# Wide attention: values, weights P, y and Wo in three fp16 parts, and VectorE's low parts one slot later

## The chip, the cores and the metric

The kernel runs on one core of a Trainium2 chip. The metric is the device time of one launch in microseconds: 2677.01 us is the median of three runs of the kernel before (2673.93 to 2681.13). The engines are TensorE (PE, with its weight loads shown as PEld), VectorE (DVE), ScalarE (ACT), GpSimd (POOL) and SyncE (SP, which only issues DMAs here).

## What is computed

The program is four transformer layers in one launch, each an attention and a feed-forward part, on x of 16 batches, 112 rows and 256 columns. Only the attention of the third layer is changed. It has 16 heads of 64, takes its keys and values from a context of 375 rows, and has a mask:

```python
qh = heads_split(q @ Wq); kh = heads_split(k @ Wk); vh = heads_split(v @ Wv)
dots = jnp.einsum('bhid,bhjd->bhij', qh, kh) * scale
dots = jnp.where(mask[:, None, :, :], mask_value, dots)
attn = jax.nn.softmax(dots, axis=-1)
out = jnp.einsum('bhij,bhjd->bhid', attn, vh)
out = out.transpose(0, 2, 1, 3).reshape(b, n, h * d)
out = out @ Wo + bo
```

Here q is the layer norm of x, k and v are the context, and the result is added to x.

## The kernel before, in words

The wide attention works on pairs of heads, 8 pairs in each of 16 batches, so 128 pairs. A loop over slots s drives every engine. Each engine has its own program, written out in this loop, and semaphores tie the programs together. An instruction waits in order, so whatever stands behind a waiting instruction on its engine waits too.

In slot s, TensorE makes the scores of pair s (`score`, L507, six fp16 matmuls into two PSUM banks), transposes the weights P of pair s-2 (`turn`, L517, six fp32 transposes), multiplies the transposed P of pair s-3 by the values (`weigh`, L532) and then does the projections that `units_at(s)` lists (`project`): a key block k in nearly every slot (L474), a value block v (L488) in six of eight, a query block q (L481) in every fourth slot of most, and the output product `out` (L494) once a batch. The k, q and v projections and the scores are fp32 products made of three fp16 matmuls each: high by low, low by high, high by high (`PARTS`). `weigh` and `out` are plain fp32 products. In the profile an fp32 matmul of these two stands as two instructions, so `weigh` has 12 a slot and `out` 16 a batch. The two heads of a pair write to the two column halves of the array in `weigh` (64 columns of weights each).

A projection goes into one of two PSUM banks in turn (`p_bank[n % 2]` for the n-th unit), and `project` waits until the unit before the last one has been emptied. For k and q, ScalarE writes the high fp16 part (`evacuate`, L351 and L355) and DVE then the low part, the product less the high part (`low`, L427 and L431). For v, ScalarE copies it out in fp32 (L360), and that alone frees the bank. For `out`, DVE adds it to x (L436).

DVE's order in a slot is: the two score reads of pair s with mask and minimum (`least_of`, L407), the reciprocal for pair s-1 (`invert`, L412), two copies of the transposed P of pair s-2 (`take_PT`, L419), and the low parts of this slot's units; in three slots (5, 37, 69) also the low part of the next group of x (`low_x`, L396). ScalarE's order is: the two exponentials of pair s (L340), every fourth slot the copy of half of y (`take_y`, L366), this slot's units, and in slots 5, 37, 69 the high part of x (L333). GpSimd scales P by the reciprocal (L302).

Slots of a batch by place: with 8b for the first pair of batch b, slots 8b+1, 8b+4, 8b+5 and 8b+7 have k and v; 8b+2 has k, v and, in the first twelve batches, q (in three of them k, q, v); 8b+6 has v, k and, in the first twelve batches, q; 8b has k; 8b+3 has the output product of the batch before, then k. The last batch has fewer.

Of the kernel before, what the change touches and what calls it, by code (L numbers as in the profile page):

```python
# [23 lines left out]
HI, LO = 0, 1  # L24
# [39 lines left out]
def chunked(w):  # L64

    return w.rearrange("(c p) m -> p c m", p=128)
# [105 lines left out]
def wide_attention_phase(nc, tag, X, XT, ident, ctxT, Wq, Wk, Wv, Wo, bo, mask):  # L172
# [3 lines left out]
    INNER = H * HD  # L176
    TURN, WEIGH = 2, 3
    NPAIR = B * NP
    FIRST, LAST = -3, NPAIR + WEIGH + 1
    V_AT = {-3: (0, 0), -1: (1, 0), 1: (2, 0), 2: (0, 1), 4: (1, 1), 6: (2, 1)}  # L180

    def units_at(s):

        found = []
        for b in range(B):
            t = s - NP * b
            found += [("k", b, t + 3)] if 0 <= t + 3 < C else []
            if b == 0:
                found += [("q", 0, t + 3)] if 0 <= t + 3 < C else []
            elif b % GT == 0:  # L190
                found += [("q", b // GT, (t + 26) // 4)] if -26 <= t <= 2 and (t + 26) % 4 == 0 else []
            found += [("v", b, V_AT[t])] if t in V_AT else []
            found += [("out", b, 0)] if t == NP + WEIGH else []
        return found

    steps = range(FIRST, LAST + 1)
    order = [unit for s in steps for unit in units_at(s)]
    number = {unit: n for n, unit in enumerate(order)}
    keys = {unit: n for n, unit in enumerate(u for u in order if u[0] == "k")}
    queries = {unit: n for n, unit in enumerate(u for u in order if u[0] == "q")}  # L200

    with ExitStack() as st:
# [5 lines left out]
        wo = m.sb("wo", [128, C, D])  # L208
# [4 lines left out]
        q16 = m.sb("q16", [128, 2, 2, C, GW], F16)  # L213
        mask_raw = m.sb("mask_raw", [S, 2, SK], mask.dtype)
        mask_add = m.sb("mask_add", [S, 2, SK])
        staged = {"k": v[:, :, 0, :], "q": v[:, :, 1, :], "v": v[:, :, 2, :]}

        wk_in, w_in, rest_in = m.sem("wk_in"), m.sem("w_in"), m.sem("rest_in")
# [7 lines left out]
        mask_made, scored, least_done, exp_done = (m.sem(n) for n in ("mask_made", "scored", "least", "exp_done"))  # L226
        inverted, P_done, turned, PT_done = (m.sem(n) for n in ("inverted", "P_done", "turned", "PT_done"))
        weighed, y_done, biased = (m.sem(n) for n in ("weighed", "y_done", "biased"))

        def load_context(sp, b):  # L230
            sp.dma_start(kc[:, b % 2, :, :], ctxT[b].rearrange("(c p) s -> p c s", p=128)).then_inc(kc_in[b % 2], 16)
# [4 lines left out]
        def fetch(sp):  # L236
            sp.dma_start(staged["k"], chunked(Wk)).then_inc(wk_in, 16)
            load_context(sp, 0)
            sp.dma_start(staged["q"], chunked(Wq)).then_inc(w_in, 16)
            sp.dma_start(staged["v"], chunked(Wv)).then_inc(w_in, 16)  # L240
            load_context(sp, 1)
            for b in range(2):
                load_mask(sp, b)
            sp.dma_start(wo[:, :, :], chunked(Wo)).then_inc(rest_in, 16)
# [14 lines left out]
        PT = m.sb("PT", [KP, 2, 2, KT * S])  # L259
# [3 lines left out]
        yT = m.sb("yT", [128, 2, C, S])  # L263
# [9 lines left out]
        with nc.Block() as block:  # L273
# [49 lines left out]
            def _(act):  # L323
# [19 lines left out]
                def evacuate(unit):  # L343
                    kind, b, c = unit
                    n = number[unit]
                    act.wait_ge(projected, n + 1)
                    src = p_bank[n % 2]
                    if kind == "k":
                        if b >= 1:
                            act.wait_ge(scored, NP * (b - 1) + c + 1)  # L350
                        act.mul(k16[:, HI, c, :], src[:, 0:SK], 1.0 / WS).then_inc(k_hi, 1)  # L351
                    elif kind == "q":
                        if b >= 2:
                            act.wait_ge(scored, NP * (GT * (b - 1) - 1) + c + 1)
                        act.mul(q16[:, b % 2, HI, c, :], src[:, 0:GW], -float(HD) ** -0.5 / WS).then_inc(q_hi, 1)  # L355
                    elif kind == "v":
                        j, w = c
                        if b >= 2:
                            act.wait_ge(weighed, NP * (b - 1))
                        act.mul(v[0:KP, b % 2, j, w * 512:(w + 1) * 512], src[0:KP, 0:512], 1.0 / WS).then_inc(emptied[n % 2], 1)  # L360

                def take_y(b, hf):
                    act.wait_ge(weighed, NP * b + 4 * hf + 4)
                    if b >= 2 and hf == 0:
                        act.wait_ge(projected, number["out", b - 2, 0] + 1)
                    act.copy(yT[:, b % 2, 4 * hf:4 * hf + 4, :],  # L366
                             y_bank[hf][:, 0:4 * S].rearrange("p (n s) -> p n s", s=S)).then_inc(y_done, 1)

                high_context(0)
                act.wait_ge(w_in, 32)  # L370
# [4 lines left out]
                for s in steps:  # L375
                    if 0 <= s < NPAIR:
                        exponentiate(s)
                    p = s - WEIGH - 1
                    if p >= 0 and p % 4 == 3:
                        take_y(p // NP, p % NP // 4)  # L380
                    for unit in units_at(s):
                        if unit[0] != "out":
                            evacuate(unit)
                    for b in range(2, B):
                        t = s - NP * b
                        if t == -9:
                            high_context(b)
                    for g in range(1, G):
                        if s == 32 * (g - 1) + 5:
                            high_x(g)  # L390

            @block.vector
            def _(dve):
# [20 lines left out]
                def take_PT(p):  # L414
                    for r in range(2):
                        dve.wait_ge(turned, 2 * p + r + 1)
                        if p >= 2:
                            dve.wait_ge(weighed, p - 1)
                        dve.tensor_copy(PT[:, p % 2, r, :], t_bank[0:KP, r, 0:KT * S]).then_inc(PT_done, 1)  # L419

                def low(unit):
                    kind, b, c = unit
# [2 lines left out]
                    if kind == "k":  # L425
                        dve.wait_ge(k_hi, keys[unit] + 1)
                        dve.scalar_tensor_tensor(k16[:, LO, c, :], src[:, 0:SK], 1.0 / WS, k16[:, HI, c, :], ALU.mult,  # L427
                                                 ALU.subtract).then_inc(emptied[n % 2], 1)
                    elif kind == "q":
                        dve.wait_ge(q_hi, queries[unit] + 1)  # L430
                        dve.scalar_tensor_tensor(q16[:, b % 2, LO, c, :], src[:, 0:GW], -float(HD) ** -0.5 / WS,  # L431
                                                 q16[:, b % 2, HI, c, :], ALU.mult, ALU.subtract).then_inc(emptied[n % 2], 1)
                    elif kind == "out":
                        dve.wait_ge(projected, n + 1)
                        dve.wait_ge(biased, b + 1)
                        dve.tensor_tensor(X[:, b, :], src[0:S, 0:D], X[:, b, :], ALU.add).then_inc(emptied[n % 2], 1)  # L436
# [25 lines left out]
            def _(pe):  # L462
                def project(unit):
# [57 lines left out]
                def weigh(p):  # L521
# [15 lines left out]
                pe.wait_ge(rest_in, 32)  # L537
                for s in steps:
                    if 0 <= s < NPAIR:
                        score(s)  # L540
# [2191 lines left out]
```

## Time and profile before

| | us |
|---|---|
| Median of three runs | 2677.01 |
| The profiled run | 2686.12 |
| Its span, first to last instruction | 2684.2 |
| PE busy in the span | 2262.7 |
| DVE busy | 1483.1 |
| ACT busy | 1281.2 |
| POOL busy | 954.4 |
| First key projection of the wide attention, from the span's start | 1320.4 |
| Its first score | 1337.9 |
| Its last step of DVE | 1987.8 |

The changed stage is a quarter of the span. The span's shares are a mean over eight stages with different limits, so they tell little of this stage; the rows further down are from the stage itself, or from stages that do the same kind of product. Times of rows count from the span's start.

### The profile page before, as it was taken

Reading aid. Unit: us, or ns where it says so; the run is one execution under the profiler, and the core shown is the slowest. Engines: PE = TensorE matmul, PEld = TensorE weight load, DVE = VectorE, ACT = ScalarE, POOL = GpSimd, SP = SyncE. Lnnn points to the kernel's source line nnn. Section 1 sums busy time; section 2 is a strip of 40 time slices with the busy share of each in tenths; the row PEclk is TensorE's granted clock in tenths of the full one; section 3 lists DMA queues with packets and bytes.
Section 4 is the critical chain, followed back from the end, with each engine's and each line's share of the span. In section 5 each row is a group of like instructions: output and inputs, shape, how many; then the busy total and the mean of one; then the engine's idle time right before and its main releaser. Section 6 shows DMA issues by size and latency. Waiting matters only on the chain. (4 is left out here: it accounts for less than half of the span.)

```text
span 2684.2 us, 60296 instructions
## 1 busy us (share of the span) xinstructions
PE 2262.7 (84%) x23000; PEld 1484.9 (55%) x23000; DVE 1483.1 (55%) x3516; ACT 1281.2 (48%) x2643; POOL 954.4 (36%) x1066
## 2 busy tenths in 40 slices
PE   4898589689999999858599999999974993899746
PEld 2555345367777777636356666666652541566523
DVE  3666482476666656456655555555555544555463
ACT  2555463265555555434355445445453542555543
POOL 3443132154445444313323233233323732333043
PEclk7898689899999999969799999999987995999868
DMA  5553271310000000010200000000023215333033
GB/s 112 107 111 81 76 235 37 106 31 14 14 14 8 14 14 2 2 32 1 90 8 13 8 13 14 8 13 8 1 79 98 68 59 121 75 76 72 19 113 109
DMA packets 118570, 139.43 MB, mean 52 GB/s; under 512 B 15072, under 2 KB 107184, under 8 KB 118288
## 3 DMA queue, kind: packets, MB, share of 16 engines
q1 hardware_dynamic: 110900, 115.39, 16.6%
q0 software_dynamic: 7392, 20.19, 2.4%
q8 instruction: 192, 3.15, 0.5%
q14 instruction: 86, 0.70, 0.1%
HBM read 93.25 MB, written 17.47 MB: 41 GB/s over the span
## 5 line engine op out<-in xcount | busy, mean ns | idle before, releaser
L850 DVE TENSOR_REDUCE a_mx<-a_pair 112x2 f32<-112x750 f32 x256 | 234.4, 934 | 203.7 <-PE a_pair L919 203.6
L302 POOL TENSOR_SCALAR a_P<-a_P,a_inv 112x375 f32<-112x375 f32 x256 | 148.4, 593 | 454.8 <-DVE a_inv L412 454.8
L1160 POOL TENSOR_TENSOR a_kp<-a_kp 125x512 f16<-125x512 f32 x192 | 217.6, 1158 | 259.2 <-ACT a_kp L1251 259.2
L786 ACT ACTIVATE a_PT<-a_pair 125x672 f32<-125x672 f32 x256 | 186.4, 731 | 101.1 <-PE a_pair L931 99.4
L340 ACT ACTIVATE a_P<-a_masked,a_least 112x375 f32<-112x375 f32 x256 | 153.5, 601 | 100.6 <-DVE a_least L407 100.6
L407 DVE CUSTOM_DVE_ANT_0 a_masked<-a_s,a_mask_add 112x375 f32<-112x375 f32 x256 | 129.6, 544 | 59.5 <-PE a_s L507 59.5
L427 DVE SCALAR_TENSOR_TENSOR a_k<-a_p,a_k 128x375 f16<-128x375 f32 x128 | 70.4, 550 | 152.9 <-ACT a_k L351 152.9
L474 PE MATMUL a_p<-a_kc,a_wk 128*128 128x375 f16 x768 | 147.0, 327 | 4.9 <-POOL a_kc L296 4.1
L1251 ACT CAST a_kp<-a_kp 125x512 f16<-125x512 f32 x192 | 110.4, 617 | 76.3 <-DVE a_kp L1313 76.3
L1393 PE MATMUL a_p<-a_kc,a_wk 128*128 128x375 f16 x768 | 142.2, 326 | 5.4 <-POOL a_kc L1152 5.4
L1294 DVE SCALAR_TENSOR_TENSOR a_k<-a_p,a_k 128x375 f16<-128x375 f32 x128 | 69.3, 547 | 139.0 <-ACT a_k L1207 138.9
L488 PE MATMUL a_p<-a_wv,a_kc 128*125 128x512 f16 x576 | 142.4, 383 | 2.6 <-DVE a_k L427 2.5
L1393 PE MATMUL a_p<-a_wv,a_kc 128*125 128x512 f16 x576 | 141.0, 385 | 0.0
L2322 PE MATMUL f_hb<-w_w1h,f_x 128*128 x588 | 136.1, 370 | 0.0
L2406 ACT ACTIVATE all_XT<-f_hb 128x512 f32<-128x512 f32 (+1 forms) x98 | 53.2, 549 | 160.1 <-PE f_hb L2322 124.2
L1313 DVE TENSOR_SCALAR a_kp<-a_p 125x512 f32<-125x512 f32 x192 | 122.7, 680 | 8.2 <-PE a_p L1424 8.2
L351 ACT ACTIVATE a_k<-a_p 128x375 f16<-128x375 f32 x128 | 61.8, 483 | 124.7 <-PE a_p L474 124.7
L517 PE MATMUL a_t<-all_ident,a_P 112*125 112x112 f32 x768 | 116.3, 287 | 0.3 <-POOL a_P L302 0.3
L419 DVE COPY a_PT<-a_t 125x336 f32<-125x336 f32 x256 | 115.4, 492 | 1.2 <-PE a_t L517 1.1
L931 PE MATMUL a_pair<-a_q,a_k 50*125 50x112 f16 (+1 forms) x1536 | 93.2, 229 | 25.6 <-DVE a_mx L850 17.5
L517 PEld LDWEIGHTS a_t<-all_ident,a_P 112*125 112x125 f32 x768 | 93.4, 188 | 36.0 <-issue 34.9
L970 PE MATMUL a_p<-a_kc,a_wk 128*128 128x375 f16 x384 | 89.5, 379 | 25.9 <-POOL a_kc L755 10.8
(415 smaller groups left out, 5170.4 us busy)
## 6 DMA issues: line engine op xcount, KB each, us to landing
a_kc<-in_ctxT SPq DMA_DIRECT2D x64, 375.0 KB, 3.6
a_k<-a_k_parts SPq DMA_DIRECT2D x192, 93.8 KB
w_stage<-in_L_ffn_W SPq DMA_DIRECT2D x32, 512.0 KB
w_stage<-in_L_ffn_ew SPq DMA_DIRECT2D x16, 512.0 KB, 7.0
w_stage<-expert_rows SPq DMA_DIRECT2D x16, 448.0 KB, 7.5
a_v_in_sb<-in_ctx SPq DMA_DIRECT2D x16, 375.0 KB
a_q<-a_q_parts SPq DMA_DIRECT2D x48, 112.0 KB, 3.6
w_stage<-in_L_ffn_W SPq DMA_DIRECT2D x16, 256.0 KB, 4.0
```

The source lines that it names most:

```text
L302: pool.tensor_scalar(P[:, p % 4, r, :], P[:, p % 4, r, :], inv[:, p % 4, r:r + 1], 1.0, ALU.mult, ALU.mult).then_inc(P_done, 1)
L340: act.activation(P[:, p % 4, r, :], masked[:, p % 2, r, :], ACT.Exp, bias=least[:, p % 4, r:r + 1], scale=-1.0, accum_out=total[:, p % 4, ...
L407: dve.tensor_tensor_reduce(masked[:, p % 2, r, :], s_bank[0:S, r, 0:SK], mask_add[:, b % 2, :], 1.0, 3e38, ALU.add, ALU.min, least[:, p % ...
L474: mm = pe.matmul(out[:, 0:SK], wk16[:, z, j, c * 128:(c + 1) * 128], kc16[:, b % 2, x, j, :], start=i == j == 0, stop=(i, j) == (2, DC - 1))
L488: mm = pe.matmul(out[0:KP, 0:512], kc16[:, b % 2, x, j, jk * KP:(jk + 1) * KP], wv16[:, z, j, w * 512:(w + 1) * 512], start=i == j == 0, s ...
L517: mm = pe.transpose(t_bank[0:KP, r, j * S:(j + 1) * S], P[:, p % 4, r, j * KP:(j + 1) * KP], ident[0:S, 0:S])
L786: act.activation(PT[:, p % 4, :, :], pair_bank[slot["turned", p]][0:KP, :, 0:KT * S], ACT.Exp).then_inc(exp_done, 1)
L850: dve.tensor_reduce(mx[:, b % 2, 2 * pair:2 * pair + 2], pair_bank[slot["score", p]][0:S, :, 0:SK], AX.X, ALU.max).then_inc(max_done, 1)
L1160: pool.tensor_tensor(kp16[:, LO, j, hf, r, :, :].rearrange("p c m -> p (c m)"), kp[:, n % 4, :], kp16[:, HI, j, hf, r, :, :].rearrange("p ...
L1313: dve.tensor_scalar(kp[:, n % 4, :], p_bank[bank][0:KP, 0:512], 0.0, EPS * WS, ALU.max, ALU.add).then_inc(f_evac, 1)
L1393: mm = pe.matmul(out, lhs(x, z, j), rhs(x, z, j), start=i == j == 0, stop=(i, j) == (2, DC - 1))
L2322: mm = pe.matmul(bank[:, 0:BW], x16[:, j % 2, x, c, :], w.w1h[:, z, c, bass.ds(e, 1), cols].rearrange("p o f -> p (o f)"), start=False, st ...
```

## The change

1. `v`, the transposed P, `y` and `Wo` are kept as a high and a low fp16 part, and `weigh` and `out` become three fp16 matmuls for each fp32 one: 18 a slot and 24 a batch. `Wo` is scaled by 64 and the result by 1/64.
2. ScalarE makes the high parts (`high_PT` twice a slot behind the exponentials, v's straight from PSUM, `take_y`, and Wo's in slots 3 to 6), and DVE the low ones (`low_PT` in place of the copies, `low_y`, `low_wo`, and v's in `low`). A bank with v is free only after DVE.
3. DVE does the low parts of the last two units of a slot in the next slot, behind that slot's score reads and ahead of `invert`. Only a unit ahead of the last two is still done in its own slot.
4. The output product stands two slots later, at 8b+13, ahead of a k and a v.
5. `Wo` is loaded into the second half of `q16`, so the second group of queries waits for its split; the wait for the last loads moves from the start of TensorE's loop to ScalarE's split of Wo.

The core of the diff; the new ScalarE and DVE functions not shown are a wait and a copy or a subtraction each, as `low_PT` is:

```diff
-            found += [("out", b, 0)] if t == NP + WEIGH else []
+            found += [("out", b, 0)] if t == NP + WEIGH + 2 else []
...
+                        if b == 1:
+                            act.wait_ge(wo_split, 4)
...
-                        act.mul(v[0:KP, b % 2, j, w * 512:(w + 1) * 512], src[0:KP, 0:512], 1.0 / WS).then_inc(emptied[n % 2], 1)
+                        act.mul(v16[0:KP, b % 2, j, HI, w * 512:(w + 1) * 512], src[0:KP, 0:512], 1.0 / WS).then_inc(v_hi, 1)
...
+                def high_PT(p):
+                    if p >= 2:
+                        act.wait_ge(weighed, p - 1)
+                    for r in range(2):
+                        act.wait_ge(turned, 2 * p + r + 1)
+                        act.copy(PT16[:, p % 2, HI, r, :], t_bank[0:KP, r, 0:KT * S]).then_inc(PT_hi, 1)
...
                     if 0 <= s < NPAIR:
                         exponentiate(s)
+                    if 0 <= s - TURN < NPAIR:
+                        high_PT(s - TURN)
+                    if 0 <= s - WO_AT < 4:
+                        high_wo(s - WO_AT)
...
+                def low_PT(p):
                     for r in range(2):
-                        dve.wait_ge(turned, 2 * p + r + 1)
-                        if p >= 2:
-                            dve.wait_ge(weighed, p - 1)
-                        dve.tensor_copy(PT[:, p % 2, r, :], t_bank[0:KP, r, 0:KT * S]).then_inc(PT_done, 1)
+                        dve.wait_ge(PT_hi, 2 * p + r + 1)
+                        dve.tensor_tensor(PT16[:, p % 2, LO, r, :], t_bank[0:KP, r, 0:KT * S], PT16[:, p % 2, HI, r, :],
+                                          ALU.subtract).then_inc(PT_done, 1)
...
+                    elif kind == "v":
+                        j, w = c
+                        dve.wait_ge(v_hi, values[unit] + 1)
+                        dve.scalar_tensor_tensor(v16[0:KP, b % 2, j, LO, w * 512:(w + 1) * 512], src[0:KP, 0:512], 1.0 / WS,
+                                                 v16[0:KP, b % 2, j, HI, w * 512:(w + 1) * 512], ALU.mult,
+                                                 ALU.subtract).then_inc(emptied[n % 2], 1)
...
-                for s in steps:
+                for s in range(FIRST, LAST + 2):
                     if 0 <= s < NPAIR:
                         least_of(s)
+                    for unit in units_at(s - 1)[-2:]:
+                        low(unit)
                     if 0 <= s - 1 < NPAIR:
                         invert(s - 1)
                     if 0 <= s - TURN < NPAIR:
-                        take_PT(s - TURN)
-                    for unit in units_at(s):
-                        if unit[0] != "v":
-                            low(unit)
+                        low_PT(s - TURN)
+                    if 0 <= s - WO_AT < 4:
+                        low_wo(s - WO_AT)
+                    p = s - WEIGH - 1
+                    if p >= 0 and p % 4 == 3:
+                        low_y(p // NP, p % NP // 4)
+                    for unit in units_at(s)[:-2]:
+                        low(unit)
...
-                        for c in range(C):
-                            mm = pe.matmul(out[0:S, 0:D], yT[:, b % 2, c, :], wo[:, c, :], start=c == 0, stop=c == C - 1)
+                        pe.wait_ge(wo_split, 4)
+                        for i, (x, z) in enumerate(PARTS):
+                            for c in range(C):
+                                mm = pe.matmul(out[0:S, 0:D], yT16[:, b % 2, x, c, :], wo16[:, z, c, :],
...
-                    for j in range(KT):
-                        for r in range(2):
-                            mm = pe.matmul(y_bank[hf][64 * r:64 * r + HD, blk * S:(blk + 1) * S],
-                                           v[0:KP, b % 2, j, (2 * c + r) * HD:(2 * c + r + 1) * HD], PT[:, p % 2, r, j * S:(j + 1) * S],
-                                           start=j == 0, stop=j == KT - 1)
+                    for i, (x, z) in enumerate(PARTS):
+                        for j in range(KT):
+                            for r in range(2):
+                                mm = pe.matmul(y_bank[hf][64 * r:64 * r + HD, blk * S:(blk + 1) * S],
+                                               v16[0:KP, b % 2, j, z, (2 * c + r) * HD:(2 * c + r + 1) * HD],
+                                               PT16[:, p % 2, x, r, j * S:(j + 1) * S],
```

DVE in slot 14 (value, key, query) before. `a_masked` and `a_least` are the score reads, `a_k` and `a_q` the low parts of this slot's key and query, and `a_PT` the copies of P:

```order
L407 ISA a_masked,a_least<-a_s,a_mask_add 112x375
L407 ISA a_least 112x1
L407 ISA a_masked,a_least<-a_s,a_mask_add 112x375
L407 ISA a_least 112x1
L412 RECIPROCAL a_inv<-a_total 112x2
L419 COPY a_PT<-a_t 125x336 x2
L427 SCALAR_TENSOR_TENSOR a_k<-a_p,a_k 128x375
L431 SCALAR_TENSOR_TENSOR a_q<-a_p,a_q 128x448
```

The same slot of DVE now:

```order
L430 ISA a_masked,a_least<-a_s,a_mask_add 112x375
L430 ISA a_least 112x1
L430 ISA a_masked,a_least<-a_s,a_mask_add 112x375
L430 ISA a_least 112x1
L460 SCALAR_TENSOR_TENSOR a_k<-a_p,a_k 128x375
L469 SCALAR_TENSOR_TENSOR a_v<-a_p,a_v 125x512
L435 RECIPROCAL a_inv<-a_total 112x2
L440 TENSOR_TENSOR a_PT<-a_t,a_PT 125x336 x2
L469 SCALAR_TENSOR_TENSOR a_v<-a_p,a_v 125x512
```

The first key and value there are slot 13's, and the value at the end is slot 14's own; slot 14's key and query now come in slot 15.

TensorE in slots 10 (its query) and 11 before, from the last projection of the one to the key of the other:

```order
L481 MATMUL a_p<-a_x,a_wq 128x448 x6
L507 MATMUL a_s<-a_k,a_q 112x375 x6
L517 MATMUL a_t<-all_ident,a_P 125x112 x6
L532 MATMUL a_y<-a_PT,a_v 64x112 x6
L494 MATMUL a_p<-a_wo,a_yT 112x256 x8
L474 MATMUL a_p<-a_kc,a_wk 128x375 x6
```

TensorE in slot 13 now, which holds the output product:

```order
L556 MATMUL a_s<-a_k,a_q 112x375 x6
L566 MATMUL a_t<-all_ident,a_P 125x112 x6
L582 MATMUL a_y<-a_PT,a_v 64x112 x18
L542 MATMUL a_p<-a_wo,a_yT 112x256 x24
L520 MATMUL a_p<-a_kc,a_wk 128x375 x6
L534 MATMUL a_p<-a_wv,a_kc 125x512 x6
```

The output product has left the slot in which y's second half is copied, and stands ahead of a key and a value; the matmuls in it and in weigh are three times as many.

## Rows read from the trace of the kernel before

**Rows 1.** Busy time by engine in a stretch, granted clock, DMA share, GB/s.

```profile
1500.00:1600.00 100.00, 96.30 (x745) 61.98 (x743) 53.53 (x168) 50.97 (x129) 31.79 (x48) 1.00 0.05 14
```

**Rows 2.** TensorE in order of time, a key-and-value slot: start, length, instruction.

```profile
1609.50 0.69 PE L507 MATMUL a_s<-a_k,a_q 64*112 64x375 f16 x6
1610.12 0.91 PE L517 MATMUL a_t<-all_ident,a_P 112*125 112x112 f32 x6
1610.96 0.80 PE L532 MATMUL a_y<-a_PT,a_v 125*64 125x112 f32 x12
1611.68 1.14 PE L474 MATMUL a_p<-a_kc,a_wk 128*128 128x375 f16 x6
1612.66 1.46 PE L488 MATMUL a_p<-a_wv,a_kc 128*125 128x512 f16 x6
1614.05 0.69 PE L507 MATMUL a_s<-a_k,a_q 64*112 64x375 f16 x6
```

**Rows 3.** List of waits, 1340 to 1980 us: total, times, longest.

```profile
PE a_p L494 <- ACT a_yT L366: 18.2, 15, 1.4
```

**Rows 4.** TensorE in order of time around an output product.

```profile
1639.27 0.80 PE L532 MATMUL a_y<-a_PT,a_v 125*64 125x112 f32 x12
1641.47 3.68 PE L494 MATMUL a_p<-a_wo,a_yT 128*112 128x256 f32 x16 [1.41 <-ACT a_yT L366]
1644.98 0.49 PE L474 MATMUL a_p<-a_kc,a_wk 128*128 128x375 f16 x2
```

**Rows 5.** TensorE in order of time in the linear attention, three fp16 parts.

```profile
723.81 2.78 PE L1496 MATMUL a_num<-a_wo,a_att 128*112 128x256 f16 x24
726.43 1.25 PE L1454 MATMUL a_kvs_sum<-a_v,a_kp 125*128 125x65 f16 x36
727.52 1.13 PE L1393 MATMUL a_p<-a_kc,a_wk 128*128 128x375 f16 x6
```

**Rows 6.** Weight loads by line, whole span: count, busy us, mean ns, idle before.

```profile
L1424 PEld LDWEIGHTS a_p<-a_pp,a_k 64*125 64x125 f16 x2304 | 73.9, 134 | 22.4 <-issue 19.7
```

**Rows 7.** DVE and ScalarE in order of time, in the slot of rows 2.

```profile
1610.23 0.55 DVE L407 CUSTOM_DVE_ANT_0 a_masked<-a_s,a_mask_add 112x375 f32<-112x375 f32 x1 [0.85 <-PE a_s L507]
...
1611.17 0.08 DVE L407 DVE_READ_ACCUMULATOR2_ANT a_least<- 112x1 f32 x1
...
1611.93 0.19 ACT L340 ACTIVATION_READ_ACCUMULATOR a_P<-a_masked,a_least 112x1 f32 x1
```

**Rows 8.** Instructions by line, 1320 to 1900 us: count, busy us, mean ns.

```profile
L427 DVE SCALAR_TENSOR_TENSOR a_k<-a_p,a_k 128x375 f16<-128x375 f32 x113 | 62.1, 550 | 134.3 <-ACT a_k L351 134.3
L351 ACT ACTIVATE a_k<-a_p 128x375 f16<-128x375 f32 x113 | 54.5, 483 | 109.0 <-PE a_p L474 109.0
L360 ACT ACTIVATE a_v<-a_p 125x512 f32<-125x512 f32 x84 | 50.1, 596 | 72.8 <-PE a_p L488 72.8
...
L431 DVE SCALAR_TENSOR_TENSOR a_q<-a_p,a_q 128x448 f16<-128x448 f32 x32 | 19.9, 623 | 32.6 <-ACT a_q L355 32.6
```

**Rows 9.** TensorE in order of time, a value-key-query slot from 1614.05.

```profile
1616.22 1.51 PE L488 MATMUL a_p<-a_wv,a_kc 128*125 128x512 f16 x6
...
1618.53 1.30 PE L481 MATMUL a_p<-a_x,a_wq 128*128 128x448 f16 x6
```

**Rows 10.** TensorE and DVE in order of time, behind the split of x.

```profile
1366.84 0.69 PE L507 MATMUL a_s<-a_k,a_q 64*112 64x375 f16 x6
...
1368.40 1.09 DVE L396 TENSOR_TENSOR a_x<-all_XT,a_x 128x896 f16<-128x896 f32 x1 [1.68 <-ACT a_x L333]
1369.41 0.54 DVE L407 CUSTOM_DVE_ANT_0 a_masked<-a_s,a_mask_add 112x375 f32<-112x375 f32 x1
...
1373.06 0.69 PE L507 MATMUL a_s<-a_k,a_q 64*112 64x375 f16 x6
```

**Rows 11.** TensorE in order of time, the first two scores.

```profile
1337.90 0.68 PE L507 MATMUL a_s<-a_k,a_q 64*112 64x375 f16 x6
...
1340.72 0.69 PE L507 MATMUL a_s<-a_k,a_q 64*112 64x375 f16 x6
```

More of the change, by code:

```diff
@@ L178, in wide_attention_phase @@
     NPAIR = B * NP
-    FIRST, LAST = -3, NPAIR + WEIGH + 1
+    FIRST, LAST = -3, NPAIR + WEIGH + 2
+    WO_AT = 3
     V_AT = {-3: (0, 0), -1: (1, 0), 1: (2, 0), 2: (0, 1), 4: (1, 1), 6: (2, 1)}
@@ L199, in wide_attention_phase @@
     keys = {unit: n for n, unit in enumerate(u for u in order if u[0] == "k")}
+    values = {unit: n for n, unit in enumerate(u for u in order if u[0] == "v")}
     queries = {unit: n for n, unit in enumerate(u for u in order if u[0] == "q")}
@@ L207, in wide_attention_phase @@
         wv16 = m.sb("wv16", [128, 2, DC, INNER], F16)
-        wo = m.sb("wo", [128, C, D])
+        wo16 = m.sb("wo16", [128, 2, C, D], F16)
         bo_bc = m.sb("bo_bc", [S, D])
@@ L215, in wide_attention_phase @@
         mask_add = m.sb("mask_add", [S, 2, SK])
+        v16 = v[:, :, :, :].rearrange("p u j e -> p (u j e)").bitcast(F16).rearrange(
+            "p (u j z e) -> p u j z e", u=2, z=2, e=INNER)
+        wo = q16[:, 1, :, :, :].rearrange("p z c s -> p (z c s)").bitcast(F32)[:, 0:C * D].rearrange("p (c d) -> p c d", d=D)
         staged = {"k": v[:, :, 0, :], "q": v[:, :, 1, :], "v": v[:, :, 2, :]}
@@ L228, in wide_attention_phase @@
         weighed, y_done, biased = (m.sem(n) for n in ("weighed", "y_done", "biased"))
+        v_hi, y_hi, PT_hi, wo_hi, wo_split = (m.sem(n) for n in ("v_hi", "y_hi", "PT_hi", "wo_hi", "wo_split"))
         def load_context(sp, b):
@@ L243, in fetch @@
                 load_mask(sp, b)
-            sp.dma_start(wo[:, :, :], chunked(Wo)).then_inc(rest_in, 16)
+            sp.dma_start(wo, chunked(Wo)).then_inc(rest_in, 16)
             sp.dma_start(bo_bc[:, :], bo.unsqueeze(0).to_broadcast([S, D])).then_inc(rest_in, 16)
@@ L258, in wide_attention_phase @@
         P = m.sb("P", [S, 4, 2, SK])
-        PT = m.sb("PT", [KP, 2, 2, KT * S])
+        PT16 = m.sb("PT16", [KP, 2, 2, 2, KT * S], F16)
         least = m.sb("least", [S, 4, 2])
@@ L262, in wide_attention_phase @@
         inv = m.sb("inv", [S, 4, 2])
-        yT = m.sb("yT", [128, 2, C, S])
+        yT16 = m.sb("yT16", [128, 2, 2, C, S], F16)
         s_bank = m.stack.enter_context(nc.psum_tensor(f"{tag}_s", [128, 2, 512], F32))
@@ L365, in take_y, with high_wo @@
                         act.wait_ge(projected, number["out", b - 2, 0] + 1)
-                    act.copy(yT[:, b % 2, 4 * hf:4 * hf + 4, :],
-                             y_bank[hf][:, 0:4 * S].rearrange("p (n s) -> p n s", s=S)).then_inc(y_done, 1)
+                    act.copy(yT16[:, b % 2, HI, 4 * hf:4 * hf + 4, :],
+                             y_bank[hf][:, 0:4 * S].rearrange("p (n s) -> p n s", s=S)).then_inc(y_hi, 1)
+                def high_PT(p):
[4 more added lines that the diff above has]
+                        act.copy(PT16[:, p % 2, HI, r, :], t_bank[0:KP, r, 0:KT * S]).then_inc(PT_hi, 1)
+                def high_wo(i):
+                    act.wait_ge(rest_in, 32)
+                    act.mul(wo16[:, HI, 2 * i:2 * i + 2, :], wo[:, 2 * i:2 * i + 2, :], WS).then_inc(wo_hi, 1)
                 high_context(0)
@@ L412, in invert, with low_y, low_wo @@
                     dve.reciprocal(inv[:, p % 4, :], total[:, p % 4, :]).then_inc(inverted, 1)
-                def take_PT(p):
+                def low_PT(p):
                     for r in range(2):
-                        dve.wait_ge(turned, 2 * p + r + 1)
-                        if p >= 2:
-                            dve.wait_ge(weighed, p - 1)
-                        dve.tensor_copy(PT[:, p % 2, r, :], t_bank[0:KP, r, 0:KT * S]).then_inc(PT_done, 1)
+                        dve.wait_ge(PT_hi, 2 * p + r + 1)
+                        dve.tensor_tensor(PT16[:, p % 2, LO, r, :], t_bank[0:KP, r, 0:KT * S], PT16[:, p % 2, HI, r, :],
+                                          ALU.subtract).then_inc(PT_done, 1)
+                def low_y(b, hf):
+                    dve.wait_ge(y_hi, 2 * b + hf + 1)
+                    dve.tensor_tensor(yT16[:, b % 2, LO, 4 * hf:4 * hf + 4, :],
+                                      y_bank[hf][:, 0:4 * S].rearrange("p (n s) -> p n s", s=S),
+                                      yT16[:, b % 2, HI, 4 * hf:4 * hf + 4, :], ALU.subtract).then_inc(y_done, 1)
+                def low_wo(i):
+                    dve.wait_ge(wo_hi, i + 1)
+                    dve.scalar_tensor_tensor(wo16[:, LO, 2 * i:2 * i + 2, :], wo[:, 2 * i:2 * i + 2, :], WS,
+                                             wo16[:, HI, 2 * i:2 * i + 2, :], ALU.mult, ALU.subtract).then_inc(wo_split, 1)
                 def low(unit):
@@ L435, in low @@
                         dve.wait_ge(biased, b + 1)
-                        dve.tensor_tensor(X[:, b, :], src[0:S, 0:D], X[:, b, :], ALU.add).then_inc(emptied[n % 2], 1)
+                        dve.scalar_tensor_tensor(X[:, b, :], src[0:S, 0:D], 1.0 / WS, X[:, b, :], ALU.mult,
+                                                 ALU.add).then_inc(emptied[n % 2], 1)
                 dve.wait_ge(w_hi, 1)
@@ L492, in project @@
                         pe.wait_ge(y_done, 2 * b + 2)
-                        for c in range(C):
-                            mm = pe.matmul(out[0:S, 0:D], yT[:, b % 2, c, :], wo[:, c, :], start=c == 0, stop=c == C - 1)
+                        pe.wait_ge(wo_split, 4)
+                        for i, (x, z) in enumerate(PARTS):
+                            for c in range(C):
+                                mm = pe.matmul(out[0:S, 0:D], yT16[:, b % 2, x, c, :], wo16[:, z, c, :],
+                                               start=i == c == 0, stop=(i, c) == (2, C - 1))
                     mm.then_inc(projected, 1)
@@ L529, in weigh @@
                             pe.wait_ge(y_done, 2 * (b - 1) + hf + 1)
-                    for j in range(KT):
-                        for r in range(2):
-                            mm = pe.matmul(y_bank[hf][64 * r:64 * r + HD, blk * S:(blk + 1) * S],
-                                           v[0:KP, b % 2, j, (2 * c + r) * HD:(2 * c + r + 1) * HD], PT[:, p % 2, r, j * S:(j + 1) * S],
-                                           start=j == 0, stop=j == KT - 1)
+                    for i, (x, z) in enumerate(PARTS):
[4 more added lines that the diff above has]
+                                               PT16[:, p % 2, x, r, j * S:(j + 1) * S],
+                                               start=i == j == 0, stop=(i, j) == (2, KT - 1))
                     mm.then_inc(weighed, 1)
-                pe.wait_ge(rest_in, 32)
                 for s in steps:
```

## Prediction

> **What bounds the kernel now.** I read the stretch table first, then single slots in order of time, then the list of waits. In the middle of the wide attention TensorE is busy 96 of 100 us at a granted clock of 1.00, its 2.4 GHz level [rows 1]. A slot is one pair of heads: score, turn, weigh, then one to three projections. A slot with two projections lasts 4.55 us on TensorE (1609.50 to 1614.05), and each of its groups starts as the one ahead lets it [rows 2]. So this stage is TensorE's own time, and a term counts only as far as it moves the start of a TensorE group. One wait is worth naming: the output product sits 18.2 us in 15 waits for ScalarE's copy of y [rows 3]. All times within a slot are counted below from the slot's first score matmul.
>
> **The output product, its part and its place.** Sixteen fp32 instructions take 3.51 us from start to next start (1641.47 to 1644.98) [rows 4]. In their place come 24 fp16 matmuls of 128*112 by 256 columns. The linear attention has just these, and 24 of them take 2.62 us to the next start (723.81 to 726.43) [rows 5]. So 0.89 us is saved 16 times: **-14.2**. The product also moves two slots back, from 8b+11 to 8b+13, while y is still copied at 8b+11 and its low part made on DVE in that slot. So the wait goes, 18.2 us, and with it 0.08 us each time that the count misses, as weigh's modelled end lies 0.08 behind the next start (0.80 against 0.72, rows 2): **-19.4**. What is late next there is the ordinary wait of that slot, below. DVE's step on the product runs while TensorE makes the key behind it, so I cost it at nothing; without that cover it would be a DVE operation of some 0.4 us.
>
> **Weigh.** Twelve fp32 instructions hold TensorE 0.72 us (1610.96 to 1611.68), 60 ns each [rows 2]. Eighteen fp16 matmuls take their place, in alternating column halves, with weights of 64 columns. No row shows that shape. Fast end: 36 fp16 matmuls of 65 columns, each with a load of its own, take 1.09 us (726.43 to 727.52), 30 ns each [rows 5]. By that 18 take 0.55 us, and I allow 0.50 for halves that run side by side. Slow end: 18 at today's 60 ns, 1.08 us. I take 0.60: the fp16 row is the nearer one, and two changes of tile mode cost a little. TensorE is then ready for a slot's first projection at 1.46 + 0.60 = 2.06, not at 2.18.
>
> Loads themselves start closely in this trace: 24 loads of 125 columns in a unit fill 0.77 us (73.9 us over 96 units), which is one per 28 ns behind the first of 134 ns [rows 6]. 
> **What TensorE waits for instead.** The two projection banks alternate, so a projection needs the bank of the last but one emptied. ScalarE alone emptied a value's bank; now DVE subtracts the high part too. And the last two low parts of a slot run in the next slot, behind that slot's score reads. The chain: DVE starts on the scores at 0.73 (1610.23), its second accumulator read is at 1.67 (1611.17), and the next operation starts there [rows 7]. A key's low part is 0.55 us, a query's 0.62 [rows 8]; their slope of 1 ns a column gives 0.69 for a value's 512 columns. With 0.05 for the signal (0.04 from the score's end, 1610.19, to DVE) [rows 2, 7] the first projection starts at 2.27 behind a key, 2.34 behind a query, 2.41 behind a value. All three lie behind 2.06, so weigh's gain is spent wherever the last slot had two projections. Of slots 5 to 127, 72 wait behind a key (+0.09 against 2.18), 4 behind a query (+0.16), 9 behind a value (+0.23): **+9.2**. In 30 slots nothing of this waits, and weigh gains 0.12: **-3.6**.
>
> **The third projection.** In 12 slots the order is value, key, query, and the query wants the value's bank. The value runs from 2.27 to 3.78 (1.51 long) [rows 9], ScalarE takes 0.60 [rows 8] to 4.41, DVE 0.69 to 5.14. So the query starts at 5.19, against 2.27 + 2.31 = 4.58 by TensorE alone (1616.22 to 1618.53) [rows 9]. That is +0.62 in nine of the slots; three slots of key, query, value wait 0.09: **+5.9**. The other three of the twelve are dearer. In the slot ahead of them DVE splits the next group of x and waits for ScalarE's half, so the score read starts 2.57 us into the slot (1366.84 to 1369.41) [rows 10]. TensorE had other work then; now its first projection stands behind that read and a key's low part, at 4.11. The same chain brings the query to 7.0, and the slot grows from 6.2 us (1366.84 to 1373.06) to 8.2: **+6.0**.
>
> **Weigh's own wait.** Slots 102, 110 and 118 have no query, so their value's low part is among the last two and ends at 2.36 of the next slot. There weigh wants it at 1.46, and the first projection comes 0.83 later than before: **+2.5**.
>
> **Start and end.** In slot 0 no turn and no weigh cover the score read. It lasts 2.82 us [rows 11]; by the chain its key would start at 2.34, its query at 3.32, and it would last 4.56: +1.7. Slots 1 to 4, with the split of Wo on ScalarE and DVE, add about as much: **+3.4** in all, with 0 and 6 as bounds. At the end each transposed P passes ScalarE (at most the 0.48 of 375 columns) [rows 8] and then DVE, and y likewise; with the wait of slot 127 I take **+2.0**.
>
> ScalarE's new copies of P, some 0.8 us a slot, stand behind its exponentials, which end at 2.6 (1611.93 and 0.19) [rows 7], and DVE's subtractions behind them end near 3.9. The next turn needs them near 4.0 in the shortest slots. I cost them at nothing; the cover there is 0.1 us.
>
> **Sum.** -14.2 - 19.4 - 3.6 = -37.2, and 9.2 + 5.9 + 6.0 + 2.5 + 3.4 + 2.0 = +29.0: together -8.2. The profiled run took 2686.1 us, 9 above the median of 2677.0. By the sum it would be 2677.9, and the median 2668.8. About 0.3%, 8 us, is what a measurement of this kernel can tell from no change, so the forecast lies on that line.
>
> **Rivals.**
> *The waits bite less.* If DVE's chain ended 0.1 us sooner, nearly all of the 9.2 would go and about 1 us of the rest: -18, 2659. For it: the gains rest on a row each, the waits on a chain that no row shows as a whole. Against it: every link of the chain is a row.
> *Weigh turns slow, and the kernel slower than before.* If fp16 products in column halves take the 60 ns of today's instructions, weigh is 1.08 and TensorE is ready at 2.54, behind DVE. Each of 115 slots is then 0.36 later, +41, with +20 of the other losses against -33.6: +28, 2705. It decides from a weigh of 0.81 on. For it: a 64-column fp16 load into half of the columns is in no row. Against it: the rows of 28 and 30 ns. The Trainium skill's rule on loads, above, ends on this side too, at an estimated 2691.
> *ScalarE and DVE fall behind.* If the new copy or the subtraction out of PSUM is longer than I took, the 0.1 us of cover in short slots goes and turn waits. With 0.15 us more in each of the 85 waiting slots the sum is +5, 2682: no change that can be measured, or slower. Break-even is 0.10.
>
> **How the numbers follow.** The sum as it stands (2658 to 2680) has 0.50, the smaller waits 0.15, ScalarE and DVE behind 0.23, slow weigh 0.12. Faster by over 0.3% comes to 0.44 (half of the first, nearly all of the second, a little of the third), within 0.3% to 0.36, slower to 0.20. The range leaves out slow weigh's far half and the thin ends: 2652 to 2692.
>
> **What would show it.** Right: weigh near 0.6 us from start to next start; the output product at 2.6 without a wait ahead; first projections at 2.27 with DVE's key line as releaser; some 0.6 us ahead of the query behind value and key; about 2 us three times behind the split of x. Wrong: weigh at 0.81 or above, first projections at 2.06, or turn and weigh waiting for P's low part, which I count at nothing.

## The result, and the profile after

The changed kernel takes 2671.04 us (median of 19 runs, 2661.8 to 2677.95), the kernel before 2675.71 in as many runs beside it. The ratio is 0.998, with an interval of 0.9972 to 0.9987: 4.7 us less, 3.5 to 7.5. That is within 0.3%. The forecast of 2668.8 and -8.2 us has the sign and the case right, but lies outside that interval, so something in the sum is off by a few us.

Busy time, share of the span and instructions of each engine, from the first part of the page after:

```profile
PE 2234.8 (84%) x23896; PEld 1471.6 (55%) x23896; DVE 1565.4 (59%) x3648; ACT 1366.1 (51%) x2903; POOL 953.9 (36%) x1066
```

TensorE is busy 27.9 us less than before, DVE and ScalarE 82 and 85 more. The span is 2666.1 us, 18.1 less than before. Most of this is not the change. From the first score to the end of DVE's last step, the stage went from 650.34 us (1337.90 to 1988.24) to 645.89 (1336.94 to 1982.83), 4.45 less. Some 1 us comes from ahead of it, and 12.7 from phases behind it whose code is the same. So the stage is judged by itself below.

TensorE after, in order of time: start, length, instruction; a slot without waits, one with the output product, and one of value, key, query:

```profile
1602.38 0.69 PE L556 MATMUL a_s<-a_k,a_q 64*112 64x375 f16 x6
...
1603.83 0.63 PE L582 MATMUL a_y<-a_PT,a_v 125*64 125x112 f16 x18
1604.40 1.14 PE L520 MATMUL a_p<-a_kc,a_wk 128*128 128x375 f16 x6
...
1606.76 0.69 PE L556 MATMUL a_s<-a_k,a_q 64*112 64x375 f16 x6
...
1609.03 2.83 PE L542 MATMUL a_p<-a_wo,a_yT 128*112 128x256 f16 x24 [0.18 <-DVE a_k L460]
1611.70 1.13 PE L520 MATMUL a_p<-a_kc,a_wk 128*128 128x375 f16 x6
...
1614.05 0.68 PE L556 MATMUL a_s<-a_k,a_q 64*112 64x375 f16 x6
...
1616.32 1.51 PE L534 MATMUL a_p<-a_wv,a_kc 128*125 128x512 f16 x6 [0.19 <-DVE a_k L460]
1617.66 1.13 PE L520 MATMUL a_p<-a_kc,a_wk 128*128 128x375 f16 x6
1619.24 1.31 PE L527 MATMUL a_p<-a_x,a_wq 128*128 128x448 f16 x6 [0.45 <-DVE a_v L469]
```

Weigh (L582) takes 0.57 us to the next start, where [rows 2] had 0.72. The slot at 1602.38 lasts 4.38, against 4.55. The output product takes 2.67 and has lost its long wait [rows 4]. In the last slot the value starts 2.27 behind the score and the query 5.19, each behind DVE.

DVE and ScalarE in that last slot, in the same form. They answer to [rows 7]:

```profile
1614.78 0.55 DVE L430 CUSTOM_DVE_ANT_0 a_masked<-a_s,a_mask_add 112x375 f32<-112x375 f32 x1 [2.45 <-PE a_s L556]
...
1615.72 0.55 DVE L460 SCALAR_TENSOR_TENSOR a_k<-a_p,a_k 128x375 f16<-128x375 f32 x1
...
1617.87 0.60 ACT L368 ACTIVATE a_v<-a_p 125x512 f16<-125x512 f32 x1 [0.55 <-PE a_p L534]
1618.49 0.69 DVE L469 SCALAR_TENSOR_TENSOR a_v<-a_p,a_v 125x512 f16<-125x512 f32 x1 [0.56 <-ACT a_v L368]
```

The key's low part ends at 1616.27, and TensorE's value starts at 1616.32. The value's low part ends at 1619.18, and the query starts at 1619.24. So the chain of score reads, low part, projection is what the slot hangs on.

The waits of TensorE in the stage (total, times, longest) have moved from y to this chain; [rows 3] is gone from the list:

```profile
PE a_p L520 <- DVE a_k L460: 10.2, 47, 1.6
PE a_p L534 <- DVE a_k L460: 8.9, 16, 2.0
PE a_p L527 <- DVE a_v L469: 4.7, 11, 0.5
...
PE a_y L582 <- issue: 3.7, 4, 0.9
...
PE a_p L542 <- DVE a_k L460: 2.7, 15, 0.2
```

One wait stands out: up to 2.0 us ahead of a value. It is the slot behind the split of x, here the second of the three, on TensorE:

```profile
1531.68 0.69 PE L556 MATMUL a_s<-a_k,a_q 64*112 64x375 f16 x6
...
1535.79 1.76 PE L534 MATMUL a_p<-a_wv,a_kc 128*125 128x512 f16 x6 [2.02 <-DVE a_k L460]
1537.35 2.08 PE L520 MATMUL a_p<-a_kc,a_wk 128*128 128x375 f16 x6
1539.23 1.84 PE L527 MATMUL a_p<-a_x,a_wq 128*128 128x448 f16 x6
1541.00 0.69 PE L556 MATMUL a_s<-a_k,a_q 64*112 64x375 f16 x6
```

The key takes 2.08 us there and 1.13 elsewhere. The stretch table says why (busy times by engine, then the granted clock, third number from the end): the three slots behind a split of x, then from the last score to the end of the stage:

```profile
1369.40:1378.98 9.58, 7.24 (x49) 3.93 (x48) 5.60 (x13) 4.98 (x11) 1.16 (x2) 0.82 0.00 0
1531.68:1541.00 9.32, 7.30 (x50) 3.89 (x49) 4.77 (x11) 4.45 (x10) 1.16 (x2) 0.82 0.00 1
1693.67:1703.25 9.58, 7.24 (x49) 3.95 (x48) 4.77 (x11) 4.45 (x10) 1.16 (x2) 0.82 0.00 0
1969.40:1982.83 13.43, 10.01 (x121) 8.41 (x120) 6.63 (x18) 5.24 (x13) 3.00 (x5) 0.87 0.01 2
```

The clock stood at 1.00, fell to the 1.2 GHz level for part of each stretch, and was back at 1.00 behind it. In the kernel before, all four stretches have 1.00 (6.22, 6.22, 6.23 and 11.62 us).

### The profile page after: what moved, and what is told of

Same layout as the page of the kernel before. It is cut to its first block and busy times, and to the rows that moved or that the text cites. A ratio compares the mean times of both kernels' runs of the same rounds, so it can differ in the third digit from the quotient of the medians.

```text
span 2666.1 us, 62362 instructions
## 1 busy us (share of the span) xinstructions
PE 2234.8 (84%) x23896; PEld 1471.6 (55%) x23896; DVE 1565.4 (59%) x3648; ACT 1366.1 (51%) x2903; POOL 953.9 (36%) x1066
## 5 line engine op out<-in xcount | busy, mean ns | idle before, releaser
L1344 DVE SCALAR_TENSOR_TENSOR a_k<-a_p,a_k 128x375 f16<-128x375 f32 x128 | 69.3, 547 | 138.9 <-ACT a_k L1257 138.8
L440 DVE TENSOR_TENSOR a_PT<-a_t,a_PT 125x336 f16<-125x336 f32 x256 | 118.1, 503 | 30.9 <-ACT a_PT L382 23.7
L1000 PE MATMUL a_y<-a_PT,a_values 125*32 125x112 f32 x3072 | 106.7, 275 | 3.2 <-ACT a_PT L836 3.0
L534 PEld LDWEIGHTS a_p<-a_wv,a_kc 128*125 128x125 f16 x576 | 78.0, 139 | 54.6 <-DVE a_k L460 16.1
```

The costliest lines, as they stand in the source:

```text
L534: mm = pe.matmul(out[0:KP, 0:512], kc16[:, b % 2, x, j, jk * KP:(jk + 1) * KP], wv16[:, z, j, w * 512:(w + 1) * 512], start=i == j == 0, s ...
```

## The experiments

"The stage" is the time from the first score to DVE's last step, and a slot's length runs from its first score matmul to that of the next. Ratios are to the kernel before.

**1. The high part of x one slot earlier.** On ScalarE, in the changed kernel:

```diff
-                        if s == 32 * (g - 1) + 5:
+                        if s == 32 * (g - 1) + 4:
```

> The changed kernel, with ScalarE's high part of x one slot earlier (slots 4, 36, 68); DVE's low part stays where it is and then finds it ready. If the three slots behind the split are long because DVE's score read, and with it the first projection, stands behind that wait, slots 6, 38 and 70 come down from 9.3 to 9.6 us to 6.4 to 6.6, the granted clock in them goes back from 0.67 to 1.00, and the kernel gains some 9 us. If only the wait counts and the lower clock would stay for another reason, slots of about 7.5 and a gain of 6. If the cost lies elsewhere (the value's chain through ScalarE and DVE), no change.

2662.79 us, 0.9957 (0.9943 to 0.997), 8.25 below the changed kernel's median. Slots 6, 38 and 70 take 6.80, 6.44 and 6.43 at a clock of 1.00, 8.8 us less than in the profile above. (The 0.67 of the expectation is the part of slot 38 behind its wait, 1535.80 to 1541.00; over the whole slot it is 0.82.) Some 3.5 of this is the clock, which the later profiles of the changed kernel have at 1.00 there without this edit (experiment 8); at one clock the edit takes 5.3 us off these slots. So the wait in them comes from the score read that stands behind the split, and this run doesn't show what brought the clock back.

**2. One low part behind, not two.**

```diff
-                    for unit in units_at(s - 1)[-2:]:
+                    for unit in units_at(s - 1)[-1:]:
...
-                    for unit in units_at(s)[:-2]:
+                    for unit in units_at(s)[:-1]:
```

> The changed kernel, but only the last unit of a slot has its low part made in the next slot; the last but one is done in its own. If the first projection of a slot waits for the key's low part behind the score reads, it now starts at 2.02 instead of 2.27 in 72 slots and instead of 2.34 or 2.42 in 13 more: 23 us, with 2.5 to 3.5 in the slots where weigh waited, 3 at the start and some 5 behind the split of x: 30 us less than the changed kernel, near 2640. If the projection waits for something else, or DVE then falls behind with the score reads so that turn and weigh wait, 10 us or less.

2638.38, 0.9863 (0.9833 to 0.9893, four runs), 32.7 below the changed kernel. Slots 0 to 126 are 29.2 us shorter than in the later profiles of the changed kernel, both at a clock of 1.00. The slots that waited behind a key go from 4.64 to 4.38 and from 3.34 to 3.08, that is TensorE's own time; slot 103 goes from 5.39 to 4.38, slot 54 from 6.43 to 6.17. Most of the waits that the forecast counted as +29 are thus the price of one choice, the second low part put behind the score reads.

**3. Weigh a third longer.** A fourth product, low by low, is added to weigh, 24 matmuls in place of 18:

```diff
-                    for i, (x, z) in enumerate(PARTS):
+                    for i, (x, z) in enumerate(((LO, LO),) + PARTS):
...
-                                               start=i == j == 0, stop=(i, j) == (2, KT - 1))
+                                               start=i == j == 0, stop=(i, j) == (3, KT - 1))
```

> The changed kernel with a fourth product, low by low, in weigh: 24 matmuls in place of 18. If a slot's first projection stands behind DVE, the 0.16 us more is free wherever the last slot had two projections and costs only in the 31 or so slots without a wait: 5 us. If TensorE's own time still sets every slot, 128 times 0.16, that is 20 us.

2671.63, 0.9985 (0.997 to 0.9999), 0.6 above the changed kernel, where 5 were expected. Slots 0 to 126 show the 5: they take 5.05 us more than in the later profiles of the changed kernel, and the end of the stage, at a clock of 1.00 here and 0.68 there, gives 2.97 back. Free slots grow by 0.15 (4.38 to 4.53), slots whose first projection waits for DVE not at all (4.64, 3.34, 6.43). In these, weigh is not what ends last. Slots 6, 38 and 70 lasted 8.40, 8.27 and 8.28 at a clock of 1.00, though their wait was nearly as long (1.88).

**4. The kernel before, with only the output product moved** (and the loop one slot longer).

```diff
-    FIRST, LAST = -3, NPAIR + WEIGH + 1
+    FIRST, LAST = -3, NPAIR + WEIGH + 2
...
-            found += [("out", b, 0)] if t == NP + WEIGH else []
+            found += [("out", b, 0)] if t == NP + WEIGH + 2 else []
```

> The kernel before with one thing of the change alone: the output product two slots later, at 8b+13, still in fp32. If the wait for y was TensorE's and nothing takes its place, 19 us less than the kernel before, and no wait of the output product for ScalarE in the list. If another wait comes last there (the value behind it needs the bank that DVE empties), less than 10.

2656.16, 0.992 (0.9892 to 0.9949, four runs), 19.6 below the kernel before. Of the waits for ScalarE's y one of 0.7 us is left, ahead of the last product. So this line alone is worth more than the whole change, and the rest of the change costs about 15 us beside it.

**5. The output product put back** to two slots earlier in the changed kernel.

```diff
-            found += [("out", b, 0)] if t == NP + WEIGH + 2 else []
+            found += [("out", b, 0)] if t == NP + WEIGH else []
```

> The changed kernel with the output product back at 8b+11, the slot in which y's second half is split. There y's low part comes off DVE near 4.6 us into the slot and the product would else start at 2.4, so 15 products wait some 2.2 us each: 33 us more than the changed kernel, less the 2 to 3 us that slots 8b+13 no longer wait ahead of it. If a wait of 2 us also takes the granted clock down, as it did in the three slots behind the split of x, product and key run slower too: up to 75 us more. If the move was worth nothing in the new kernel, no change.

2717.25, 1.0154 (1.0132 to 1.0175, two runs), 46 above the changed kernel. TensorE around the product of the batch in slot 51:

```profile
1614.69 0.63 PE L582 MATMUL a_y<-a_PT,a_v 125*64 125x112 f16 x18
1617.76 2.80 PE L542 MATMUL a_p<-a_wo,a_yT 128*112 128x256 f16 x24 [2.43 <-issue]
1620.39 1.13 PE L520 MATMUL a_p<-a_kc,a_wk 128*128 128x375 f16 x6
```

DVE in that slot:

```profile
1614.91 0.69 DVE L469 SCALAR_TENSOR_TENSOR a_v<-a_p,a_v 125x512 f16<-125x512 f32 x1
1615.51 0.61 DVE L464 SCALAR_TENSOR_TENSOR a_q<-a_p,a_q 128x448 f16<-128x448 f32 x1
...
1616.20 0.92 DVE L440 TENSOR_TENSOR a_PT<-a_t,a_PT 125x336 f16<-125x336 f32 x2
1617.04 0.61 DVE L445 TENSOR_TENSOR a_yT<-a_y,a_yT 128x448 f16<-128x448 f32 x1
```

The list of waits has 34.1 us in 14 waits here. The row names no releaser, but y's low part ends at 1617.65 and the product starts at 1617.76. Slot 51 shows this wait at a clock of 1.00. The wait is 2.43 us in all 15 batches, but behind it the clock fell in 11 of them. Slots 19 and 51 in the stretch form:

```profile
1440.06:1449.94 9.88, 7.45 (x62) 6.33 (x62) 3.68 (x10) 2.93 (x8) 1.16 (x2) 0.83 0.00 0
1613.24:1621.45 8.21, 5.78 (x62) 4.66 (x61) 3.68 (x10) 2.93 (x8) 1.16 (x2) 1.00 0.01 2
```

Four of the 15 slots take 8.21 us at 1.00, the other 11 take 9.60 to 11.17 at 0.69 to 0.83, some 19 us together above 8.21 each, where the expectation allowed up to 75. At 1.00 the move costs 2.2 us a batch (slots 51 to 53 together), 33 us in all, where some 30 were expected. The end of the stage, at 1.00 here and 0.68 in the later profiles of the changed kernel, gives 3.1 back. In the kernel before, the wait was 1.41 [rows 4] and the clock 1.00 over the whole stage. So the move is worth more in the new order (46 us) than in the kernel before (19.6) for two reasons: y is ready later, and the clock falls behind most of the longer waits.

**6. The low parts ahead of the score reads**, both of them still one slot late:

```diff
-                    if 0 <= s < NPAIR:
-                        least_of(s)
                     for unit in units_at(s - 1)[-2:]:
                         low(unit)
+                    if 0 <= s < NPAIR:
+                        least_of(s)
```

> The changed kernel with DVE making the last slot's two low parts ahead of the slot's score reads, not behind. The first projection no longer waits behind the reads (0.25 to 0.4 us in 85 slots, and weigh's wait in slots 103, 111, 119 goes), but the reads start at 1.4, not 0.73, behind the value's low part, so exponentials and P's parts come 0.6 later and turn waits some 0.4 us in the short slots: 10 to 14 us less than the changed kernel. If the score read is what the slot hangs on, slower than the changed kernel.

2673.69, 0.999 (0.998 to 1.0001), 2.7 above the changed kernel, where 10 to 14 less were expected unless the slot hangs on the score read. The first projections are free (slot 56 takes 3.09, slot 103 4.38), but slots 49, 50 and 44 take 5.10, 6.24 and 4.84, against 4.38, 5.81 and 4.38. Waits of that kernel in the stage:

```profile
DVE a_PT L440 <- ACT a_PT L382: 142.9, 126, 1.1
...
PEld a_t L566 <- POOL a_P L308: 26.0, 31, 2.2
PE a_t L566 <- DVE a_PT L440: 16.3, 31, 2.1
```

With the score read late, the exponentials and the parts of P come late, and turn waits instead. This order moves the wait; experiment 2 takes it away.

**7. Experiments 1 and 2 together, and then the key ahead of the value** where a slot has value, key and query:

```diff
+        if [u[0] for u in found] == ["v", "k", "q"]:
+            found = [found[1], found[0], found[2]]
```

> Only the last unit late, and ScalarE's part of x one slot earlier, together. With one late unit slots 6, 38 and 70 still last 7.6 to 8.3 us; with the split out of the way they should come to 6.2, 5 us less, so 38 us less than the changed kernel, near 2633. If the two gains overlap fully, no better than one late unit alone (2638).

> As the one before, and in the slots of value, key, query the key goes first, so that the query wants the key's bank, not the value's. The value's chain through ScalarE and DVE holds the query back by some 0.6 us in 12 slots there; these should come from 6.17 to 5.6: 7 us less than with both alone, near 2627. If the value's chain is then late for weigh of the next slot (1.46 us into it), no gain.

Together 2636.45, 0.9849 (0.9833 to 0.9866): 1.9 below experiment 2 alone. By the three slots it is 3.8 (8.25, 7.62 and 7.63 go to 7.31, 6.18 and 6.18), between the two expectations. With the key first 2630.38, 0.9819 (0.9801 to 0.9837), and the slots of key, value, query take 5.64 instead of 6.18: 6.1 us less by the medians, where 7 were expected. This version beats both kernels, the one before by 1.8%, some 45 us.

**8. The changed kernel profiled twice more.**

> The changed kernel itself, profiled once more. In its first profile the three slots behind the split of x lasted 9.58, 9.32 and 9.58 us at a granted clock of 0.82; with the output product put back, the same code in these slots, with the same wait of 2.02 us, lasted 8.41, 8.27 and 8.27 us at 1.00. If the fall of the clock belongs to this kernel's order of work, the slots last 9.3 to 9.6 again. If it differs from run to run, they may last 8.3 to 8.4 here.

> The changed kernel once more, with the same two expectations as the run before: 9.3 to 9.6 us at 0.82 if the fall belongs to the kernel, 8.3 to 8.4 us at 1.00 if it differs from run to run.

2673.39 and 2674.01 us. The same four stretches in the second of the three profiles, with the same columns:

```profile
1372.10:1380.51 8.41, 5.80 (x51) 3.36 (x50) 5.51 (x13) 4.98 (x11) 1.16 (x2) 1.00 0.00 0
1533.19:1541.46 8.27, 5.80 (x49) 3.35 (x48) 4.77 (x11) 4.45 (x10) 1.16 (x2) 1.00 0.00 1
1694.17:1702.44 8.27, 5.80 (x50) 3.35 (x50) 4.77 (x11) 4.45 (x10) 1.16 (x2) 1.00 0.00 0
1968.61:1984.43 15.82, 12.48 (x121) 10.71 (x120) 6.72 (x18) 5.26 (x13) 3.00 (x5) 0.68 0.01 2
```

The third profile has the same four lengths and clocks. TensorE's wait ahead of the value in slot 38 is 2.02 us again, and the key is back at 1.12, here in the second profile:

```profile
1537.30 1.51 PE L534 MATMUL a_p<-a_wv,a_kc 128*125 128x512 f16 x6 [2.02 <-DVE a_k L460]
1538.65 1.12 PE L520 MATMUL a_p<-a_kc,a_wk 128*128 128x375 f16 x6
```

So the same instructions with the same wait ran at full clock in two profiles, and in one the clock fell. In those two the clock fell at the end of the stage instead, further than in the first profile: 15.82 us at 0.68 against 13.43 at 0.87. The first of the two expectations did not hold: the fall is not fixed by the order of work alone. The stage takes 644.79 and 644.80 us in these profiles, 5.55 less than before.

## Why the prediction was right, and where it was off

Predicted against measured, in us:

| step | predicted | first profile | the other two |
|---|---|---|---|
| weigh, start to next start | 0.60 | 0.57 | |
| output product, the same | 2.62 | 2.67 | |
| slot without waits | -0.12 | -0.16 | -0.16 |
| first projection behind a key | 2.27 | 2.27 | |
| first projection behind a value | 2.41 | 2.42 | |
| query behind value and key | 5.19 | 5.19 | |
| slots 103, 111, 119, each | +0.83 | +0.84 | +0.84 |
| slots 0 to 4 | +3.4 | +3.35 | +3.35 |
| slots 6, 38, 70 together | +6.0 | +9.81 | +6.28 |
| slots 0 to 126 together | -9.3 | -6.26 | -9.74 |
| from the last score to the end | +1.1 | +1.81 | +4.20 |
| the stage | -8.2 | -4.45 | -5.55 |

(The +1.1 is the forecast's +2.0 less the 0.89 that it books for the last output product; -9.3 is -8.2 less 1.1. That -9.74 comes so near to -9.3 is in part luck: the 30 free slots gave some 1.2 us more than booked, the output product some 0.8 less.)

**The path was right.** The gains and the waits that eat them sit where the forecast put them. Weigh's price was the least certain, and the fp16 rows at 30 ns [rows 5] were the right guide: 18 matmuls in 0.57 us are 32 ns each. The loads fill 62.9 us in 128 units, 0.49 each. By the Trainium skill (TensorE: Matmul & The Clock Gate, LDWEIGHTS), a load of 64 columns would be an estimated 53 ns and weigh 0.96 us. The trace doesn't agree, as these are 22 ns apart behind a first of 110.

Durations that the chain used, by line from 1320 to 1985 us (count, busy us, mean ns):

```profile
L440 DVE TENSOR_TENSOR a_PT<-a_t,a_PT 125x336 f16<-125x336 f32 x256 | 118.1, 503 | 30.9 <-ACT a_PT L382 23.7
...
L382 ACT CAST a_PT<-a_t 125x336 f16<-125x336 f32 x256 | 96.5, 425 | 2.2 <-PE a_t L566 2.1
L582 PE MATMUL a_y<-a_PT,a_v 125*64 125x112 f16 x2304 | 81.9, 217 | 3.9 <-issue 3.7 <-DVE a_PT L440 0.2
...
L469 DVE SCALAR_TENSOR_TENSOR a_v<-a_p,a_v 125x512 f16<-125x512 f32 x96 | 65.5, 682 | 11.8 <-ACT a_v L368 11.8
...
L582 PEld LDWEIGHTS a_y<-a_PT,a_v 125*64 125x64 f16 x2304 | 62.9, 110 | 18.0 <-issue 4.7 <-DVE a_PT L440 0.3
```

The value's low part was taken at 0.69 by its slope; it is 0.682. ScalarE's and DVE's work on P was costed at nothing, and turn waits 0.5 us in all, behind the last score.

**The step that failed** is the size of two terms, the +6.0 behind the split of x and the +2.0 at the end. Both price a wait of TensorE by its length at full clock. At the split TensorE waits longest in one piece (2.02 us), and at the end several times running (0.94, 0.53 and 1.33 us). There the clock falls behind the first two waits, as the first profile shows:

```profile
1969.40:1973.50 4.10, 2.64 (x35) 2.05 (x34) 3.26 (x11) 2.98 (x8) 1.16 (x2) 1.00 0.01 2
1974.00:1977.00 3.00, 3.00 (x37) 2.66 (x38) 1.43 (x3) 1.37 (x4) 1.83 (x3) 0.50 0.02 5
```

At a clock of 1.00 the terms hold: the three slots add 6.28 in the later profiles. No profile of the changed kernel has its end at 1.00, but those of its variants do. The end takes 12.70 us at 1.00 in experiment 5 and in the last version of experiment 7, 1.08 more than before, 12.85 in experiment 3 with its longer weigh, and 14.36 at 0.88 in the version of experiment 7 without the key first, with the same code there. What came on top is the clock: some 3.5 us at the split in one profile (9.81 less 6.28), and some 0.7 or 3.1 at the end. With both terms at full clock the stage would come to -9.74 + 1.08 = -8.7, against -8.2.

So the measured 4.7 us fits the stage as profiled (4.45 and 5.55), and the 2.7 to 3.8 us to the forecast are shown in the rows of the clock. How often the clock falls at either place over the 19 runs is open; the three profiles show each of them at least once. Of the other runs of the new order, three have the end at 1.00 (experiments 3, 5 and the last of 7) and four at 0.69 to 0.88.

**The rivals.** That the waits bite less did not come true: they bite to 0.01 us. Slow weigh did not come true either: 0.57, where it would decide from 0.81 on. Experiment 3 shows that 0.15 us more costs next to nothing but in the slots without waits, since the others stand behind DVE. ScalarE and DVE falling behind did not happen in the changed order; it does in experiment 6, where the score reads come late.

## What to carry to other kernels

Where a bank is freed by two engines in a row, ask which of the late steps the next slot's first instruction needs: with one low part behind the score reads most slots stood at TensorE's own time here, and a second one cost 29 us in the slots, 33 by the medians. Time each part of a change alone: the moved output product gave 19.6 us, and the change as a whole a quarter of that. When a sum ends in a wait of TensorE, look whether the granted clock holds behind it, and carry the lower level as a bound.

## What was not expected of the hardware

The clock's fall differs for the same instructions from run to run, and within a run from batch to batch. Behind a wait of 2.02 us it fell in all three slots of one profile (0.82 over the slot, the key at 2.08 us for 1.13) and in none of two others. In experiment 5 it stayed at 1.00 behind the same wait, and behind a wait of 2.43 us it fell in 11 of 15 batches and stayed in four. At the end of the stage it fell behind waits of 0.94 and 0.53 us, and stayed behind the same two (0.93 and 0.53) in the last version of experiment 7. At the start of the stage, with waits of 1.66 and 1.59 us in slots 0 and 1, it stayed at 1.00. The length of a single wait does not tell it; what does is open.
